# A graph network kernel: edge records loaded in seven parts beside the send pass by SP alone, and row buffers for the values' gathers released when the keys pass ends

**Trace summary.** How to read it: one execution, slowest core, us unless ns; L and a number is a source line. 1 busy time by engine, 2 the same in 40 slices (tenths; PEclk the granted TensorE clock), 3 DMA queues, 4 the chain that set the end, 5 groups by cost and what they waited for, 6 DMA issues and landing times.

```text
span 3936.4 us, 55031 instructions
## 1 busy us (share of the span) xinstructions
PE 2949.5 (75%) x10862; PEld 1828.6 (46%) x10863; DVE 2190.2 (56%) x7119; ACT 680.9 (17%) x1769; POOL 1507.7 (38%) x1736
## 2 busy tenths in 40 slices
PE   2105777775777877777768887777777899999998
PEld 1103444443444644444456676653333576555754
DVE  5705666663444358888878888867777100453002
ACT  0001222220001322222210000013554000353000
POOL 0004777771000047777747777720000122001443
PEclk6557888888998988888866767756778999999999
DMA  2122222224664134443433333331333354101887
GB/s 91 35 20 62 102 99 101 100 101 125 179 179 123 43 83 106 107 107 106 103 66 103 102 103 103 104 39 51 124 123 119 114 149 145 34 1 64 278 272 234
DMA packets 338969, 423.06 MB, mean 107 GB/s; under 512 B 182634, under 2 KB 256560, under 8 KB 338518
## 3 DMA queue, kind: packets, MB, share of 16 engines
q0 software_dynamic: 94512, 295.27, 25.1%
q1 hardware_dynamic: 208024, 120.68, 11.1%
q10 hardware_dynamic: 36238, 4.74, 0.8%
HBM read 312.03 MB, written 112.79 MB: 108 GB/s over the span
## 4 chain that ended last, share of the span: by engine, by line
PE 31%; DVE 9%; issue 3%; POOL 3%; DMA 3%; ACT 1%; DVEq 0%; ACTq 0%; POOLq 0%
PE PSA L836 14%; PE PSA L958 5%; PE PSA L800 4%; POOL G L428 3%; DVE S L1505 3%; PE PSA L1014 2%; DMA G<-tab_v,srci 2%; DVE S L1506 1%; PE PSA L959 1%; PE PSA L1016 1%; PE PSA L795 1%; DMA G<-tab_k,srci 1%; PE PSA L1051 1%; DVE acc L1233 1%; DVE work L1433 1%
## 5 line engine op out<-in xcount | busy, mean ns | idle before, releaser
L428 POOL DMA_INDIRECT G<-tab_k,srci x448 | 425.9, 951 | 644.1 <-DMA tab_v<-KV 507.9
L446 POOL DMA_DIRECT2D G<-tab_A x375 | 201.5, 538 | 1100.7 <-PE PSA L836 629.5
L418 POOL DMA_INDIRECT tab_m<-G,posi x448 | 436.4, 974 | 469.7 <-DVE G L1253 436.2
L854 PE MATMUL PSA<-ident,oh 128*128 128x128 f32 x896 | 312.2, 349 | 327.1 <-DVE oh L1222 324.0
L428 POOL DMA_INDIRECT G<-tab_v,srci x448 | 438.9, 980 | 174.8 <-issue 110.4
L958 PE MATMUL PSA<-work,oh 128*128 128x256 f32 x896 | 421.0, 564 | 51.0 <-DVE work L1433 37.6
L592 ACT COPY ohT<-PSA 128x128 f32<-128x128 f32 x896 | 237.6, 265 | 1178.4 <-PE PSA L854 1146.8
L1222 DVE TENSOR_SCALAR oh<-iota_f,dstl 128x128 f32<-128x128 f32 x1344 | 407.2, 304 | 5.2 <-DVE near L1354 0.7
L854 PEld LDWEIGHTS PSA<-ident,oh 128*128 128x128 f32 x896 | 146.5, 164 | 567.3 <-DVE oh L1222 541.8
L863 PE MATMUL PSA<-X,ohT 128*128 x896 | 362.2, 496 | 50.5 <-DVE G L1251 40.7
L913 PE MATMUL PSA<-Q,ohT 128*128 x896 | 364.3, 499 | 16.8 <-DVE gru L1325 9.0
(11 more groups left out here) (314 smaller groups left out, 4018.8 us busy)
## 6 DMA issues: line engine op xcount, KB each, us to landing
G<-tab_A POOLq DMA_DIRECT2D x375, 320.0 KB
G<-tab_m SPq DMA_DIRECT2D x448, 129.0 KB, 2.2
tab_A<-G SPq DMA_DIRECT2D x125, 320.0 KB, 2.1
WT<-tab_m SPq DMA_DIRECT2D x544, 1.0 KB
tab_m<-G,posi POOLq DMA_INDIRECT x448, 2.5
G<-tab_k,srci POOLq DMA_INDIRECT x448, 2.8
G<-tab_v,srci POOLq DMA_INDIRECT x448, 2.8
rec<-tab_rec ACTq DMA_DIRECT2D x224, 6.5 KB, 1.8
```

The costliest lines, as they stand in the source:

```text
L418: pool.indirect_dma_start(tab_m[0:E, :], bass.IndirectOffsetOnAxis(ap=posi[:, t:t + 1], axis=0), G[:, t % GR, :MW], None, bounds_check=E - ...
L428: pool.indirect_dma_start(G[:, t % GR, :p.w], None, p.table, bass.IndirectOffsetOnAxis(ap=srci[:, t:t + 1], axis=0)).then_inc(p.rows[t % G ...
L854: pe.transpose(PS[r % 2][:, 0:P], oh[:, r, :], ident[:, :]).then_inc(s_(name + "_ohT"), 1)
```

**Timings so far.**

| what | us |
|---|---|
| median of 3 runs | 3943.06 |
| lowest, highest | 3930.35, 3943.09 |
| the profiled execution | 3938.15 |
| its span, first to last instruction | 3936.4 |
| busy: PE, DVE, ACT, POOL | 2949.5, 2190.2, 680.9, 1507.7 |
| mean granted TensorE clock | 0.826 of full speed |

**Computes.**

```python
x = norm(x + segment_sum(edge_weight[:, None] * x[dst], src) @ W0.T + b0)
q, k, v = heads(x @ Wq.T) / SCALING, heads(x @ Wk.T), heads(x @ Wv.T)
a = segment_softmax(einsum(k[src], q[dst]) + edge_attr_8, dst)
x = norm(x + segment_sum(v[src] * a, dst) @ Wo.T)
x = norm(x + gru(segment_sum(x[src] + rel[edge_type], dst), x))
x = norm(x + mlp(gcn(relu(gcn(x)))))
```

**Change tried.** The 448 record loads are issued by SP alone, written out one by one instead of looped, in seven parts of CH = 64 columns; the parts count two semaphores in turn, `rec_in[0]` and `rec_in[1]`, and SP waits, from the third part on, until the part before last has landed. ACT's loads and its two waits ahead of them are gone. DVE prepares 64 columns at a time (`places(c)`): the first part ahead of the send pass, part c + 1 after the message of step 48 of part c. Two operations of a part (`rec` masked, `srci`) are issued without a wait between them. POOL waits for `places` again at each 64th scatter. DVE's send pass is written out step by step (`piped`) instead of looped (`staged`). PE's advance count for the values stands ahead of its first products after the keys pass, right behind its wait for `m_near`.

```diff
@@ -26,6 +26,7 @@
 GT = 5
 GW = GT * P
 GH = GW // 2
+CH = 64
 CUT = 3 * P
 SLOTS = 4
 NA = 6
@@ -341,7 +342,9 @@
         ld_w, ld_x, ld_e = s_("ld_w"), s_("ld_x"), s_("ld_e")
         blank, consts = s_("blank"), s_("consts")
         wt_t, wt_c = s_("wt_t"), s_("wt_c")
-        recs_done, rec_out, rec_in = s_("recs_done"), s_("rec_out"), s_("rec_in")
+        recs_done, rec_out = s_("recs_done"), s_("rec_out")
+        rec_in = [s_(f"rec_in{k}") for k in range(2)]
+        assert T % CH == 0
         v_set, pe_set = s_("v_set"), s_("pe_set")
         tabs = s_("tabs")
         assert GROUPS % 2 == 0 and 4 * GROUPS * 4 <= 512
@@ -411,8 +414,9 @@
                                pattern=[[1, P]], channel_multiplier=-1).then_inc(consts, 1)
 
 
-            pool.wait_ge(s_("places"), 1)
             for t in range(T):
+                if t % CH == 0:
+                    pool.wait_ge(s_("places"), t // CH + 1)
                 pool.wait_ge(pm.added, t + 1 + PR)
                 pool.wait_ge(pm.oh, t + 1)
                 pool.indirect_dma_start(tab_m[0:E, :],
@@ -465,15 +469,6 @@
                 if r % U == 0:
                     self.held = loaded(self.eng, bs_row[self.k], t, NB - 1)
                 return self.held[r % U]
-
-        def rec_loads(eng, name, begin, end):
-
-            with eng.Fori(begin, end) as i:
-                first = loaded(name, as_row[0], Step(i * U, 0), E)
-                for u in range(U):
-                    eng.dma_start(column(rec, Step(i * U, u), RECW, 0, RECW),
-                                  tab_rec[bass.ds(first[u], P), :]).then_inc(rec_in, 16)
-
 
         @block.sync
         def _(sp):
@@ -499,7 +494,14 @@
             sp.dma_start(tab_m[E:E + P, :], G[:, 0, 0:MW]).then_inc(rec_out, 16)
             sp.wait_ge(rec_out, 64)
             sp.wait_ge(v_set, 3)
-            rec_loads(sp, ET.SP, 0, TURNS // 2)
+            for c in range(T // CH):
+                if c > 1:
+                    sp.wait_ge(rec_in[c % 2], 16 * CH * (c // 2))
+                for t in range(c * CH, (c + 1) * CH, U):
+                    first = loaded(ET.SP, as_row[0], t, E)
+                    for u in range(U):
+                        sp.dma_start(column(rec, t + u, RECW, 0, RECW), tab_rec[bass.ds(first[u], P), :]
+                                     ).then_inc(rec_in[c % 2], 16)
             sp.wait_ge(s_("b_cnt"), 1)
             sp.dma_start(tab_c.rearrange("(s g) o -> s (g o)", g=NG), bcol[0:NB, 0:NG]).then_inc(b_cc, 16)
             sp.wait_ge(b_cc, 16)
@@ -572,10 +574,6 @@
                 act.wait_ge(wt_t, r + 1)
                 act.copy(WT[:, :, r * P:(r + 1) * P],
                          PS[r % 4][:, 0:2 * P].rearrange("p (c n) -> p c n", c=2)).then_inc(wt_c, 1)
-
-            act.wait_ge(rec_out, 64)
-            act.wait_ge(v_set, 3)
-            rec_loads(act, ET.Activation, TURNS // 2, TURNS)
 
             def norm_std(name):
                 def stage(b, r, turn):
@@ -930,6 +928,7 @@
             turn_scores(GROUPS - 1)
 
             pe.wait_ge(s_("m_near"), GROUPS + 1)
+            pe.sem_inc(pv.used, AHEAD)
             for k in range(GRP):
                 last = pe.matmul(PS[k // 4][0:H, k % 4 * 4 * GROUPS:(k % 4 + 1) * 4 * GROUPS],
                                  ident[:, k * H:(k + 1) * H], near[:, :], start=True, stop=True)
@@ -959,7 +958,6 @@
                 pe.matmul(PS[4 + r % PR][:, D:WW], oh[:, r % U, :], shares[:, turn % 2, r, :], start=True, stop=True
                           ).then_inc(pv.used, 1)
 
-            pe.sem_inc(pv.used, AHEAD)
             turn_shares(0)
             piped(T, (0, sum_values), size=GRP)
 
@@ -1201,20 +1199,25 @@
             link(dve.tensor_copy(bcol[0:NB, 0:NG], PS[3][0:NB, 0:NG]))
             link(dve.tensor_tensor(bcol[0:NB, 0:NG], bcol[0:NB, 0:NG], bcol[0:NB, 1:NG + 1], ALU.subtract))
             dve.sem_inc(s_("b_cnt"), 1)
-            dve.wait_ge(rec_in, 16 * T)
             dve.wait_ge(v_set, 3)
-            link(dve.tensor_tensor(dstl[:, :], dstl[:, :], recf3[:, :, R_DST], ALU.add))
-            link(dve.tensor_scalar(small_t[:, :], dstl[:, :], 0.0, None, ALU.is_ge))
-            link(dve.scalar_tensor_tensor(small_t[:, :], dstl[:, :], float(P), small_t[:, :], ALU.is_lt, ALU.mult))
-            link(dve.tensor_tensor(recf3[:, :, R_BIAS:], recf3[:, :, R_BIAS:],
-                                   small_t[:, :, None].to_broadcast([P, T, H]), ALU.mult))
-
-            link(dve.tensor_scalar(small_t[:, :], small_t[:, :], -float(NOEDGE), float(NOEDGE), ALU.mult, ALU.add))
-            link(dve.tensor_tensor(rec3[:, :, R_POS], rec3[:, :, R_POS], small_t[:, :], ALU.add))
             link(dve.memset(posi[:, T:], 0))
-            link(dve.tensor_copy(posi[:, 0:T], rec3[:, :, R_POS]))
-            link(dve.tensor_copy(srci[:, 0:T], recf3[:, :, R_SRC]))
-            dve.sem_inc(s_("places"), 1)
+
+            def places(c):
+                dve.wait_ge(rec_in[c % 2], 16 * CH * (c // 2 + 1))
+                k = slice(c * CH, (c + 1) * CH)
+                link(dve.tensor_tensor(dstl[:, k], dstl[:, k], recf3[:, k, R_DST], ALU.add))
+                link(dve.tensor_scalar(small_t[:, k], dstl[:, k], 0.0, None, ALU.is_ge))
+                link(dve.scalar_tensor_tensor(small_t[:, k], dstl[:, k], float(P), small_t[:, k], ALU.is_lt, ALU.mult))
+                link.put(dve.tensor_tensor(recf3[:, k, R_BIAS:], recf3[:, k, R_BIAS:],
+                                           small_t[:, k, None].to_broadcast([P, CH, H]), ALU.mult))
+                link.put(dve.tensor_copy(srci[:, k], recf3[:, k, R_SRC]))
+                link.join()
+                link(dve.tensor_scalar(small_t[:, k], small_t[:, k], -float(NOEDGE), float(NOEDGE), ALU.mult, ALU.add))
+                link(dve.tensor_tensor(rec3[:, k, R_POS], rec3[:, k, R_POS], small_t[:, k], ALU.add))
+                link(dve.tensor_copy(posi[:, k], rec3[:, k, R_POS]))
+                dve.sem_inc(s_("places"), 1)
+
+            places(0)
 
             def onehot(ready):
                 def stage(t, r, turn):
@@ -1253,8 +1256,12 @@
                 dve.tensor_scalar(G[:, r, D:MW], column(recf, t, RECW, R_SRC, 2),
                                   1.0, None, ALU.mult).then_inc(pm.oh, 1)
 
+            def next_places(t, r, turn):
+                if t % CH == CH - 16 and t // CH + 1 < T // CH:
+                    places(t // CH + 1)
+
             dve.sem_inc(pm.added, PR)
-            staged(dve, T, GR, (4, onehot(s_("send_1h"))), (0, message))
+            piped(T, (4, onehot(s_("send_1h"))), (0, message), (0, next_places), size=GR)
 
 
             dve.wait_ge(pm.oh, T)
```

**Estimate beforehand.** Each pass has its own limit: the record loads before the first one-hot, then POOL's scatters and gathers. From 3938.15 us, -116.1 (start) + 3 (parts) - 11.2 (values) = -124.3 gave 3814 us, range 3797 to 3838.

**After the run.** Faster: a run takes 3.5% less time than it did.

| | before | after |
|---|---|---|
| median, us | 3943.07 of 4 runs | 3805.94 of 4 runs |
| lowest, highest | 3930.35, 3945.79 | 3797.51, 3808.09 |
| the profiled execution, its span | 3938.15, 3936.4 | 3808.09, 3806.3 |

The ratio is 0.9654, with a 95% interval of 0.9628 to 0.9680: 137 us less by the medians, 130 by the two profiled executions. The forecast was 3814 us, 124.3 less. The direction and the range hold. The fall of the medians was missed by 12.8 us, about as much as one stage gave that the forecast had as unchanged.

What follows compares the result with a forecast made beforehand.

Steps and rivals of the forecast that it cites:

- loads by SP alone and the first part: Ahead of the send pass: 64 loads at 0.627 us, preparation 2.3, first one-hot at 216.8 instead of 332.88, 116.1 us saved.
- cover of the later parts on DVE: Send pass: the full ring of 16 rows, some 17 us, hides DVE's six later preparations of 2.3 us from POOL.
- what the parts take from POOL: Send pass: scatters slowed beside DVE's six later preparations, 0.5 us each as for gathers beside a softmax, 3 us lost.
- Whole blocking: Send pass, rival: POOL blocked for six whole preparations, 13.8 us instead of 3, time 3825 us; chance 0.07.
- the 1.93 us gap: Start of the values: second gather 1.93 us late beside DVE's clearing of acc, read as partly bearing out the port-blocking rule.
- POOL's pace beside SP's loads: Send pass: 384 loads now run during the scatters; their cost to POOL was taken as 0.
- The rival that ends slower than before: Send pass: each of 384 loads holds POOL for 0.627 us, the pass grows by 241, time 4055 us; chance 0.03.
- the values: Pass over the values: buffers freed when the keys end let gathers start at some 1996 instead of 2017.55; 11.2 us saved.
- the stand ahead of gather 16: Start of the values: after 16 early gathers POOL stands some 10 us until PE's first use frees a buffer.
- From there PE is faster than POOL: Values after gather 26: PE outruns POOL, the ring drains, and POOL sets the pace as before.
- The rival of all 21.5 us: Values: the whole earlier start of the gathers, 21.5 us, is gained instead of 11.2; time 3804 us, chance 0.05.
- the one of nothing: Values, rival: PE at its lower level sets the pass, so the early release gains nothing; time 3825 us, chance 0.06.

Runs made afterwards that it cites:

- Release alone: The kernel before with only PE's advance count for the values moved right behind its wait for m_near: 3937.41 us, ratio 0.9976.
- parts alone: The kernel after with PE's advance count for the values put back in its old place, leaving the seven-part record loads: 3817.08 us, ratio 0.9669.

**Why the prediction was right, and where it was wrong.**

**Right: loads by SP alone and the first part.** 116.1 us were forecast and 116.5 came (first one-hot 332.88 to 216.38; last scatter 909.5 to 793.0). The terms: 0.614 us a load against 0.627; the preparation 2.4 against 2.3; the one-hot at 216.4 against 216.8. What carried this is that 64 loads stand ahead of the pass and not 448 shared by two engines; the choice of the written-out row of pair loads, and not a looped one, brought the sum 2.6 to 3.8 us nearer.

**Right: cover of the later parts on DVE.** No part waits for records, and no wait of DVE's reaches POOL. With CH = 16 the cover is absent at one place, the second scatter, and it costs 3.0 us there: with one row in the ring there is no cover.

**Mis-sized: what the parts take from POOL.** 3 us were charged, from four gathers beside a softmax. Measured are 0.1 for six parts and at most 0.7 for thirteen. The step from gathers to scatters failed for the kernel after: the 1.01 to 1.13 us of four gathers did not recur. They do recur in small at CH = 16, one scatter of 1.08 us for about every second part, 0.09 us a part on the mean and not 0.5. Whole blocking, 13.8 us, is refuted with it, and so is, for this work, the price that I drew from the rule of the Trainium skill, "SBUF — State Buffer", section "Who interferes with whom".

**Misread: the 1.93 us gap.** I laid it to DVE's clearing of `acc`. In the kernel after the clearing comes 16 us later; the gap stands again behind the first gather, 1.93 us, and the three gathers beside the clearing take 0.94 and 0.95. Release alone and parts alone have the gap too, 1.93 us each. Its cause stays open; the keys' pass shows none behind its first gather.

**Right: POOL's pace beside SP's loads.** 79 scatters in 100 us either way. The rival that ends slower than before asked for 0.32 us a load; it is 0.

**Right in mechanism, a little off in size: the values.** Forecast 11.2; 11.0 with the release alone, 9.3 in the trace of after; by the medians, 9.1 with the release alone. The steps came out as told, from the first gather beside PE's first product to the stand ahead of gather 16 (7.06 us; I had said some 10, but the 1.93 us gap and two long gathers put the sixteen off by 3). Up to step 10 the sum held: beside the first trace of before, gather 26 comes 11.4 us nearer to the keys' last gather (11.7 forecast). What failed in that trace is "From there PE is faster than POOL": PE stayed at its lower level until 1933, POOL was held to its pace for so long, and the lead is 10.1 us at gather 42 and 9.3 at the last. How much of the rest is spread between traces was not separated. The rival of all 21.5 us is out, and so is the one of nothing.

**Missing: the take pass.** The sum took all that the diff doesn't name as unchanged. That pass follows at once on the send pass, and SP sets it; it gave 13.3 us, by the place of an unedited loop. Nothing in the trace of before told how a turn would come out at another place. But its 0.745 us a load against 0.627 written out was there to be read as a doubt about SP's loops, and neither the sum nor the range had a word for it. These 13.3 us are about what the forecast of 124.3 lacks beside the fall of the medians, 137.1; the other misses nearly cancel.

Together: -116.5 + 0.1 - 13.5 - 9.3 - 2.5 (from the values to the first dense product) + 10.6 (that product, at the clock of the first trace of before) + 1.0 for what is left = -130.1.

**What to carry to other kernels.**

A pass that waits for the whole of a load can begin at its first part, where the later loads (0.61 us) outrun the pass's step (1.28 us); parts may be small until the first of them meets another limit, here DVE free at 187.5 to 188.4 us. Where one engine's issue of transfers sets a pass, compare its time per transfer looped and written out (here 0.715 and 0.633): that edit was worth 37 us and touched nothing else. And compare every stage with a second trace of the kernel before, the untouched ones too: one of these gave 13 us that were real, and one seemed to take 10.6, of which 8.0 lie between two traces of the kernel before.

**What the runs showed of the hardware.**

- The same loop on SP takes 5.71 or 5.95 us a turn, by its place in the program alone; twenty idle counts ahead of it made the pass 14.7 us shorter (333.2 to 318.5). The one execution of that kernel took 3929.08, beside a median of 3946.5 for the kernel before on that chip.
- A scatter's period on POOL, 1.28 us, did not change beside transfers issued by SP, nor measurably beside the preparations of 64 columns (DVE operations of 0.2 to 0.7 us). Beside those of 16 columns (0.17 to 0.30 us) single scatters took 1.08 instead of 0.97.
- Two gathers of the values' first sixteen took 1.70 and 1.61 us instead of 0.95, beside small DVE operations on 8 partitions (1875.87 to 1877 and 1881.5 to 1882.5), while those beside a clearing of 128 x 7000 took 0.95. With the release alone two are long as well (1.64 and 1.60), the eighth and the twelfth where these are the seventh and the eleventh. In all six traces with the release one gather that begins during the two scans of that chain (L1408, L1409) takes 1.60 to 1.73; what sets it apart was not tried.
- How long PE stays at 1.2 GHz at the start of the values differs between traces of nearly the same work: some 17 us before, 40 after.
